# Weighted sums of two key tiles in every second step, with four slots of exponentials and three slots of stacks

### What does this kernel compute?

```python
def _L0_attn_a_ref(query, key, value, Wqkv, Wproj, bproj):      # query = layernorm(x)
    ...
    mixed = x @ Wqkv.T
    mixed = mixed.reshape(sq, b, nh, 3, hn)                     # 16 heads of 16
    q, k, v = mixed[..., 0, :], mixed[..., 1, :], mixed[..., 2, :]
    ...
    attn = jnp.einsum('gqd,gkd->gqk', q, k) * norm
    attn = jax.nn.softmax(attn, axis=-1)
    ctx = jnp.einsum('gqk,gkd->gqd', attn, v)
    ...
    out = ctx @ Wproj.T + bproj
x = x + _L0_attn_a_ref(_layernorm(x), ...)
x = x + _L0_ffn_ref(_layernorm(x), ...)
x = x + _L0_attn_b_ref(_layernorm(x), ...)
x = x + _L0_ffn_ref(_layernorm(x), ...)
```

### What does the change do?

The weighted sums of steps ks-2 and ks-1 are both done in every even step, head by head, and the last two of a batch at its end; `PB` gets four slots instead of two, and an exponential waits for the weighted sum four steps back. The stacks of queries and keys get three slots, taken in turn by the quad's number, instead of four. The projection to values reads the normalized rows in `XNT` directly, and the copy `XB` with its DMA goes. `XN0` is allocated in another place.

```diff
--- before
+++ after
@@ -40,7 +40,9 @@
 STACK_DMAS = 2 * PARTS
+STACKS = 3
 SCORE_BANKS = 3
+PB_STEPS = 4
 ROW_BANK, ROW_BANKS = 3, 3
@@ -233,22 +235,21 @@
         XIN = sb("XIN", [P, TB, D], stack=att)
-        XB = sb("XB", [P, KT, S], stack=att)
         VS = sb("VS", [P, TB, D], stack=att)
...
         R = sb("R", [P, HALF], stack=att)
+        XN0 = sb("XN0", [P, 2, D], stack=att)
         wqk = sb("wqk", [P, KT, NQ, P], stack=att)
         wv = sb("wv", [P, KT, D], stack=att)
-        KS = sb("KS", [P, NQ, QH, S], BF16, stack=att)
-        QS = sb("QS", [P, NQ, QH, S], BF16, stack=att)
+        KS = sb("KS", [P, STACKS, QH, S], BF16, stack=att)
+        QS = sb("QS", [P, STACKS, QH, S], BF16, stack=att)
         VQ = sb("VQ", [P, 2, TB, QH, 2 * HD], stack=att)
-        PB = sb("PB", [P, 2, QH, HALF], stack=att)
+        PB = sb("PB", [P, PB_STEPS, QH, HALF], stack=att)
         CU = sb("CU", [P, 2, HALF], stack=att)
...
         NR = sb("NR", [QH * TB, P], stack=att)
-        XN0 = sb("XN0", [P, 2, D], stack=att)
         RC = sb("RC", [P, 4, QH], stack=att)
@@ -372,7 +373,7 @@
         stack_ready = [sem(f"stack_ready{j}") for j in range(NQ)]
-        xb_ready, v_ready, vq_ready = sem("xb_ready"), sem("v_ready"), sem("vq_ready")
+        v_ready, vq_ready = sem("v_ready"), sem("vq_ready")
         max_scored, max_taken, nm_red, nmT_ready = sem("max_scored"), sem("max_taken"), sem("nm_red"), sem("nmT_ready")
@@ -430,28 +431,22 @@
-            def load_xb(b):
-
-                sp.dma_start(XB[:, :, :], XNT[:, :, ds(b * XCOLS + PAD, S)]).then_inc(xb_ready, 16)
-
             def load_stacks(j, n):
...
                     rows = slice(HD * r, HD * r + HD)
-                    sp.dma_start(QS[rows, j, :, :].rearrange("d m t -> d (m t)"), HML[0:P // 2, Q_PART[r], :]).then_inc(stack_ready[j], 16)
-                    sp.dma_start(KS[rows, j, :, :].rearrange("d m t -> d (m t)"), HML[P // 2:P, K_PART[r], :]).then_inc(stack_ready[j], 16)
+                    sp.dma_start(QS[rows, (n - 1) % STACKS, :, :].rearrange("d m t -> d (m t)"), HML[0:P // 2, Q_PART[r], :]).then_inc(stack_ready[j], 16)
+                    sp.dma_start(KS[rows, (n - 1) % STACKS, :, :].rearrange("d m t -> d (m t)"), HML[P // 2:P, K_PART[r], :]).then_inc(stack_ready[j], 16)
...
                     sp.wait_ge(part_ready, n)
-                    sp.dma_start(QS[ROWS + r:ROWS + r + 1, j, :, :].rearrange("r m q -> r (m q)"), NMS[:, r, :]).then_inc(nm_loaded[j], 16)
+                    sp.dma_start(QS[ROWS + r:ROWS + r + 1, (n - 1) % STACKS, :, :].rearrange("r m q -> r (m q)"), NMS[:, r, :]).then_inc(nm_loaded[j], 16)
             load_x(0)
-            sp.wait_ge(misc_free, PAIRS)
-            load_xb(0)
             load_stacks(0, 1)
@@ -464,10 +459,6 @@
                 for j in range(NQ):
-                    if j == 2 and not last:
-                        sp.wait_ge(v_ready, b * 4 + 4)
-                        sp.wait_ge(misc_free, b * BATCH_USES + (FIRST_USES + LN_USES))
-                        load_xb(b + 1)
                     if not (last and j >= 2):
@@ -637,13 +628,13 @@
             pool.wait_ge(split_done, 4)
-            for j in range(NQ):
+            for j in range(STACKS):
                 if j > 0:
...
-            pool.wait_ge(ks_ones, NQ)
+            pool.wait_ge(ks_ones, STACKS)
             pool.memset(ones[:, :], 1.0).then_inc(tri_ready, 1)
@@ -837,10 +828,11 @@
                         step = (b * NQ + j) * KS_STEPS + ks
-                        act.wait_ge(pv_done, step + 1)
+                        if step >= PB_STEPS:
+                            act.wait_ge(pv_done, step + 3 - PB_STEPS)
                         for m in range(QH):
                             act.wait_ge(score_ready, step * QH + m + 1)
-                            act.activation(PB[:, ks % 2, m, :], ps[:, (step * QH + m) % SCORE_BANKS, :], ACT.Exp,
+                            act.activation(PB[:, ks % PB_STEPS, m, :], ps[:, (step * QH + m) % SCORE_BANKS, :], ACT.Exp,
                                            scale=float(HD) ** -0.5).then_inc(exp_done, 1)
@@ -1092,11 +1084,10 @@
                 shared_bank(use)
-                pe.wait_ge(xb_ready, 16 * (b + 1))
                 for s in range(2):
...
                     for kt in range(KT):
-                        mm = pe.matmul(ps[:, 7, s * D:(s + 1) * D], XB[:, kt, t * P:(t + 1) * P], wv[:, kt, :],
+                        mm = pe.matmul(ps[:, 7, s * D:(s + 1) * D], XNT[:, kt, b * XCOLS + PAD + t * P:b * XCOLS + PAD + (t + 1) * P], wv[:, kt, :],
                                        start=(kt == 0), stop=(kt == KT - 1))
@@ -1106,8 +1097,8 @@
                     pe.wait_ge(max_taken, unit - ROW_BANKS + 1)
-                pe.matmul(ps[:, ROW_BANK + unit % ROW_BANKS, :], QS[0:ROWS, j, m, qt * P:(qt + 1) * P],
-                          KS[0:ROWS, j, m, kh * HALF:(kh + 1) * HALF], start=True, stop=True).then_inc(max_scored, 1)
+                pe.matmul(ps[:, ROW_BANK + unit % ROW_BANKS, :], QS[0:ROWS, q % STACKS, m, qt * P:(qt + 1) * P],
+                          KS[0:ROWS, q % STACKS, m, kh * HALF:(kh + 1) * HALF], start=True, stop=True).then_inc(max_scored, 1)
@@ -1117,10 +1108,11 @@
                 half, kt = ks // TB, ks % TB
+                slot = step // KS_STEPS % STACKS
                 n = step * QH + m
                 pe.wait_ge(exp_done, n + 5 - SCORE_BANKS)
-                pe.matmul(ps[:, n % SCORE_BANKS, :], KS[0:SROWS, j, m, kt * P:(kt + 1) * P],
-                          QS[0:SROWS, j, m, half * HALF:(half + 1) * HALF], start=True, stop=True).then_inc(score_ready, 1)
+                pe.matmul(ps[:, n % SCORE_BANKS, :], KS[0:SROWS, slot, m, kt * P:(kt + 1) * P],
+                          QS[0:SROWS, slot, m, half * HALF:(half + 1) * HALF], start=True, stop=True).then_inc(score_ready, 1)
@@ -1132,7 +1124,7 @@
                 mm = pe.matmul(ps[32 * m:32 * m + 32, 6, :], VQ[:, j % 2, kt, m, :],
-                               PB[:, ks % 2, m, :],
+                               PB[:, ks % PB_STEPS, m, :],
                                start=(kt == 0), stop=(kt == TB - 1))
@@ -1160,7 +1152,7 @@
                 row_scores(1, 1, n)
-            pe.wait_ge(ks_ones, NQ)
+            pe.wait_ge(ks_ones, STACKS)
@@ -1179,14 +1171,16 @@
                                 scores(j, step, ks, arg)
-                            if job == "weigh":
-                                if ks > 0:
-                                    weigh_values(q, j, ks - 1, arg)
-                                elif j > 0:
-                                    weigh_values(q - 1, j - 1, KS_STEPS - 1, arg)
+                            if job == "weigh" and ks % 2 == 0:
+                                for back in (2, 1):
+                                    if ks > 0:
+                                        weigh_values(q, j, ks - back, arg)
+                                    elif j > 0:
+                                        weigh_values(q - 1, j - 1, KS_STEPS - back, arg)
                         side_jobs(b, j, q, base, last, ks)
-                for m in range(QH):
-                    weigh_values(b * NQ + (NQ - 1), NQ - 1, KS_STEPS - 1, m)
+                for back in (2, 1):
+                    for m in range(QH):
+                        weigh_values(b * NQ + (NQ - 1), NQ - 1, KS_STEPS - back, m)
                 side_jobs(b, NQ - 1, b * NQ + (NQ - 1), base, last, KS_STEPS)
```

### Where does the old version spend its time?

How to read it: one execution, slowest core, us unless ns; L and a number is a source line. 1 busy time by engine, 2 the same in 40 slices (tenths; PEclk the granted TensorE clock), 3 DMA queues, 4 the chain that set the end, 5 groups by cost and what they waited for, 6 DMA issues and landing times.

```text
span 1853.0 us, 25602 instructions
## 1 busy us (share of the span) xinstructions
PE 1754.3 (95%) x8030; PEld 812.1 (44%) x8031; DVE 1243.8 (67%) x2448; ACT 938.1 (51%) x1848; POOL 516.2 (28%) x602
## 2 busy tenths in 40 slices
PE   4999999999999999999898999988999999989998
PEld 2123333333433333332274566544646474645665
DVE  2888887988788888887065322676686767763224
ACT  1057766777667776777732333245362626323331
POOL 2411110111111101110313365211516161734651
PEclk9589999999999999999999999998999999999999
DMA  5232223232232222220312322410000000043226
GB/s 107 35 58 33 45 26 49 36 57 36 35 51 26 42 35 35 36 36 10 103 54 114 97 88 82 134 40 23 1 29 1 28 0 23 0 172 99 88 79 199
DMA packets 63189, 103.76 MB, mean 56 GB/s; under 512 B 10737, under 2 KB 39538, under 8 KB 62834
## 3 DMA queue, kind: packets, MB, share of 16 engines
q1 hardware_dynamic: 53682, 80.24, 20.1%
q0 software_dynamic: 7680, 20.98, 3.7%
q10 hardware_dynamic: 1728, 1.27, 0.2%
HBM read 44.39 MB, written 23.07 MB: 36 GB/s over the span
## 4 chain that ended last, share of the span: by engine, by line
PE 79%; DVE 6%; POOL 5%; issue 4%; ACT 3%; DMA 1%; SPq 0%; POOLq 0%; DVEq 0%; ACTq 0%
PE ps L1134 14%; PE ps L1109 13%; PE ps L1122 12%; PE ps L1358 7%; PE ps L1374 3%; PE ps L1089 3%; PE ps L1447 3%; PE ps L1311 3%; PE ps L1437 3%; PE ps L1265 2%; PE ps L1270 2%; DVE MX L1607 2%; POOL G L750 2%; PE ps L1221 1%; PE ps L1430 1%
## 5 line engine op out<-in xcount | busy, mean ns | idle before, releaser
L843 ACT ACTIVATE PB<-ps 128x512 f32<-128x512 f32 x1024 | 544.4, 601 | 257.0 <-PE ps L1122 256.0
L1607 DVE TENSOR_REDUCE MX<-ps 128x1 f32<-128x512 f32 x1024 | 637.8, 682 | 34.1 <-PE ps L1109 29.1
L1109 PE MATMUL ps<-KS,QS 96*128 96x512 bf16 x1024 | 408.8, 401 | 1.8 <-DVE MX L1607 1.4
L1122 PE MATMUL ps<-QS,KS 99*128 99x512 bf16 x1024 | 346.0, 381 | 4.3 <-ACT PB L843 4.1
L1134 PE MATMUL ps<-PB,VQ 128*32 128x512 f32 x2048 | 275.7, 605 | 0.2
L1109 PEld LDWEIGHTS ps<-KS,QS 96*128 96x128 bf16 x1024 | 99.9, 98 | 327.8 <-DVE MX L1607 272.4
L1122 PEld LDWEIGHTS ps<-QS,KS 99*128 99x128 bf16 x1024 | 99.1, 98 | 133.3 <-ACT PB L843 67.5
L1869 DVE TENSOR_TENSOR H<-ps,SGR 128x256 f32<-128x256 f32 x80 | 34.0, 425 | 178.0 <-ACT SGR L929 178.0
L1358 PE MATMUL ps<-ARENA,XRT 128*128 x320 | 150.8, 593 | 0.7 <-ACT XRT L923 0.7
L621 POOL TENSOR_TENSOR HML<-R,zeros 128x512 bf16<-128x512 f32 x32 | 40.7, 1273 | 345.0 <-DVE R L1596 345.0
L629 POOL TENSOR_TENSOR VQ<-VS,zeros 128x512 f32<-128x512 f32 x16 | 20.3, 1271 | 308.3 <-PE ps L1134 254.2
(11 more groups left out here) (242 smaller groups left out, 2510.1 us busy)
## 6 DMA issues: line engine op xcount, KB each, us to landing
QS<-HML SPq DMA_DIRECT2D x96, 128.0 KB, 6.2
KS<-HML SPq DMA_DIRECT2D x96, 128.0 KB, 6.6
ARENA<-in_w_gu SPq DMA_DIRECT2D x16, 512.0 KB, 6.9
experts_x<-XS SPq DMA_DIRECT2D x16, 512.0 KB, 2.9
XS<-experts_y SPq DMA_DIRECT2D x16, 512.0 KB, 5.0
XIN<-in_x SPq DMA_DIRECT2D x16, 256.0 KB, 4.2
XB<-XNT SPq DMA_DIRECT2D x4, 1024.0 KB, 4.7
X<-in_x SPq DMA_DIRECT2D x4, 1024.0 KB, 10.1
```

What stands on the lines that cost most here:

```text
L843: act.activation(PB[:, ks % 2, m, :], ps[:, (step * QH + m) % SCORE_BANKS, :], ACT.Exp, scale=float(HD) ** -0.5).then_inc(exp_done, 1)
L1109: pe.matmul(ps[:, ROW_BANK + unit % ROW_BANKS, :], QS[0:ROWS, j, m, qt * P:(qt + 1) * P], KS[0:ROWS, j, m, kh * HALF:(kh + 1) * HALF], sta ...
L1122: pe.matmul(ps[:, n % SCORE_BANKS, :], KS[0:SROWS, j, m, kt * P:(kt + 1) * P], QS[0:SROWS, j, m, half * HALF:(half + 1) * HALF], start=Tru ...
L1607: dve.tensor_reduce(MX[:, n:n + 1], ps[:, ROW_BANK + (q * MAX_UNITS + n) % ROW_BANKS, :], AX.X, ALU.max).then_inc(max_taken, 1)
```

### How fast was the old version?

| | |
|---|---|
| median of three runs | 1854.1 us (1852.08 to 1857.54) |
| the profiled execution | 1854.72 us, span 1853.0 us, mean granted TensorE clock 0.975 |
| busy over the span | TensorE 95%, VectorE 67%, ScalarE 51%, GpSimd 28% |
| chain that ended last | TensorE 79%, VectorE 6%, GpSimd 5%, issue 4%, ScalarE 3% |
| weighted sums (line 1134) | 2048 instructions, 275.7 us busy, 14% of the chain |
| row scores (line 1109) | 1024, 408.8 us busy, 13% of the chain |
| scores (line 1122) | 1024, 346.0 us busy, 12% of the chain |
| exponentials (line 843) | 1024, 544.4 us busy, 257.0 us idle before them |
| row maxima (line 1607) | 1024, 637.8 us busy, 34.1 us idle before them |

### What was predicted before the run?

TensorE, with almost no free time in attention, was taken as the bound; -1.25 + 0.18 = -1.07 us per quad, -17 us for 16 quads, gave 1838 us, range 1815 to 1868.

### Did it help?

Slower: a run takes 1.8% more time than it did.

The changed kernel takes 1888.39 us (median of four runs, 1887.52 to 1889.95) against 1854.16 us before: ratio 1.0184, 95% interval 1.0166 to 1.0201. It is slower by about 34 us, and the time lies above the range that was forecast. The profiled execution has a span of 1886.0 us against 1853.0 us.

A forecast was written before the change was run, and what follows sets the result against it.

The forecast's parts named there:

- TensorE's saving: Attention stage: two weighted sums done together cost 1.93 us instead of 2.18, 0.25 us less per pair of steps.
- The rival: Attention's double sums: column groups hold each other up, about 4.3 us a sum, kernel about 2115 us; slower overall 0.26.
- Quiet pairs: Attention pairs without side products: VectorE's loop estimated at 5.74 us against 5.68, so 0.06 us lost.
- pairs with side work: Five of eight pairs per quad, with TensorE side products: other engines catch up, 0.25 us stays gained, -1.25 per quad.
- The rest of the change: Dropped copy, fourth stack and its fill: off the path, no size given.

### Why was the prediction wrong in its direction?

The cause of the 34 us: two sums in one step bunch TensorE's work, and the two engines that read its score banks can't cover the bunch. Put back to one sum in every step, with all the rest of the change kept, the kernel took 1851.84 us, ratio 0.9997 to the kernel before (0.9986 to 1.0009). With the maxima on VectorE taken over half of their columns in both kernels, which leaves half of the keys out of them, the gap between the two fell from 34.2 to 10.1 us; so VectorE is the engine that holds most of the doubled steps. What remains is in part the same: in each of the 28 pairs of steps with a projection to queries and keys TensorE still waits 0.44 us for a maximum that stands behind the projection's remainder on VectorE. In the pairs without side work or without row scores it is ScalarE that holds the pair.

**TensorE's saving: right.** The prediction said that the column groups don't hold each other up, so that a double sum costs 1.93 us with the change over from product to product, where two single ones cost 2.18. It takes 1.88 us up to the next product, 1.97 with the same 0.09 us for the change over, so 0.21 us are saved and not 0.25; and the four groups load their third weights together 0.46 us after the sum's start, 464.11 against 463.65. The rival, that groups would block each other (4.3 us a sum, about 2115 us in all), did not happen. The Trainium skill, "TensorE: Matmul & The Clock Gate", in "The mechanism", says that matmuls start and end strictly in program order. By that rule both products of one head would have to start ahead of the next head's, and the double sum would take at least the 4.3 us of the rival, an estimate; this trace disagrees, with 1.88 us, and the measurement decides.

**Quiet pairs: right.** Pairs without side work were estimated as held by VectorE at 5.74 us against 5.68; they take 5.76, and 5.68 with the maxima over half of their columns. For ScalarE no such loop was worked out: behind a double sum it is idle 1.65 us, its eight exponentials take 4.03, and the 5.68 that these make leave none of the 0.21 us to be gained, however fast VectorE is.

**The step that failed: pairs with side work.** The prediction took the side products of TensorE as pauses in which VectorE and ScalarE catch up, so that 0.25 us would stay gained in five pairs of eight, -1.25 us in each quad of heads. They lose instead: in the third quad of each of the first three batches, which holds no other side work, the two pairs with a context transpose lose 0.09 us each, the two with a projection 0.88 each and the one with the maxima's transpose 0.35, together +2.3 us. The three pairs left lose 0.17 us, where 0.18 was forecast; that the sums are so near is in part luck, as it is 0.08, 0.08 and 0.01 and not 0.06 each.

Most of it comes from the projections. Behind a projection comes a chain that is not TensorE's alone: the projection ends, ScalarE takes the high part (0.60 us), VectorE the remainder (0.69 us), and only then can VectorE, which works in order, take the maxima that stand behind it: a row score starts at 338.82 and takes 0.38 us, and its maximum starts only at 340.26. In that time VectorE does not catch up; it is blocked, 1.21 us ahead of the remainder. In the trace of the kernel before, with one sum in every step, the next sum ran beside the late maxima (sum at 330.54, maxima at 330.58). With the sums in even steps alone, the odd step has only row scores and scores, so TensorE waits for the maxima, and the next double sum starts after the last of them: 8.33 us against 7.45 in 25 pairs, +0.66 in three more, together +24.0 of the 42.2 us lost in the pairs. Moving the projections behind the odd steps shows that it is their place that counts: the pair then takes 7.21 us, 0.24 less than before the change, about the saving that was forecast. That kernel still takes 1869.50 us. Six of the moved projections met other side work, so that the 28 pairs together are 0.9 us longer than before the change, and the other pairs keep their 18.2 us.

The same failure stands behind two smaller terms: row statistics on VectorE between two double sums cost +6.3 us in nine pairs, and the transpose and split of the maxima +3.6 us in fourteen. With the maxima over half of their columns most of these pairs fall from 6.55 to 5.75 us and from 6.15 to 5.68, so there too VectorE holds them.

**A term that was left out.** At the end of the last batch there are hardly any row scores and maxima, and the steps were never bound by TensorE: 4.79 us a pair, held by the chain of score, exponential and bank. There a double sum is only a longer gap for ScalarE, 1.21 us in a pair instead of twice 0.33; nine pairs lose 0.44 to 0.75 us each, 4.6 us together, and the shorter maxima don't change them (5.23 us).

**The rest of the change: right.** The copy, the fourth stack and its fill were said to be off the path; kept without the double sums they make no measurable difference (1851.84 us).

On the engines that read PSUM, the Trainium skill, "TensorEngine Tiling (Array Packing)", in "PSUM Bottleneck", warns that tiling speeds up TensorE but not the engines that empty PSUM, which may become the limit. Both kernels tile the array in the same way, so the change does not test the warning itself; but the limit moved in the way that it describes: the weighted sums' busy time fell from 275.7 to 249.0 us, and the row scores' wait for VectorE's maxima rose from 1.4 to 30.2 us.

**Left open.** What follows attention is 5.3 us shorter in the profiled execution of the changed kernel than before, with the same code; with the single sums put back it is 2.9 us shorter, and so it is in the kernel before with its maxima over half of their columns. So part of it is not tied to the change; it was not followed up. That ScalarE holds the quiet pairs once the maxima are short, and the pairs at the end, was read from its timeline and not tried by shortening the exponentials.

### What carries over to other kernels?

When an engine at 99% busy feeds two others through a few banks, saving its time by doing its long item twice as long and half as often can lose: compare the length of the uninterrupted item with what the banks hold (here three maxima, 1.88 us, against a double sum of 1.88 us plus the hand-overs, which left VectorE idle for 0.72 us), and look at what the feeding engine will have to do in the step that is left empty. A side product is a pause for the other engines only if they have no part in it: follow it through every engine that works in order before counting it as slack. If the long item is doubled all the same, put the side products into the steps without it; here that won back 18.9 of the 34 us.

### What the chip showed

Sixteen half-products issued head by head, four in a row for each column group, ran as side by side as the groups allow: 1.88 us, where two sums of eight took 1.00 us each. The weights were loaded eight at the start and then four and four, 0.46 and 0.89 us later (463.65, 464.11, 464.54), all four groups in step.
